# Softmax rows divided on GpSimd ahead of the transposes in layers 2 and 3, and layer 0's transposed tiles copied by ScalarE alone

### What does this kernel compute?

```python
q = (h @ Wq.T).reshape(B, S, 16, 64).transpose(0, 2, 1, 3)
k, v = ...                                   # likewise; 4 kv heads, each repeated 4 times
scores = jnp.einsum('bhqd,bhkd->bhqk', q, k) * 64 ** -0.5
scores = scores + causal                     # -inf above the diagonal
probs = jax.nn.softmax(scores, axis=-1)
out = jnp.einsum('bhqk,bhkd->bhqd', probs, v)
return out.transpose(0, 2, 1, 3).reshape(B, S, 1024) @ Wo.T
```

### What was edited?

In layers 2 and 3, VectorE takes the reciprocal tile by tile, and GpSimd multiplies the exponentials of each row with it in place, in SBUF, ahead of the turns; the turns wait for GpSimd instead of ScalarE. The spreading on TensorE, the tile rT and the multiplication of the output are gone; VectorE copies the output to oT. Scores run three tiles ahead and exponentials two, where it was two and one. In layer 0 all copies of turned blocks are ScalarE's.

```diff
 # layers 2 and 3, GpSimd
-                with pool.Fori(0, B) as b:
-                    ln_pool_rstd(nc, pool, t, b)
+                def normalise(n, i):
+                    wait_apart(pool, t.rinv_done, n * NT + (i + 1))
+                    for h in range(H):
+                        r = (i % SLOTS) * H + h
+                        row = t.sc[:, i % SLOTS, h, 0:(i + 1) * P]
+                        nc.gpsimd.tensor_scalar(row, row, t.rinv[:, r:r + 1], None, ALU.mult).then_inc(t.norm_done, 1)
...
+                    for s in range(NT):
+                        if s + 1 < NT or more:
+                            normalise(*at(n, s + 1))
 # TensorE
                     if c == turns_of[i][0]:
-                        pe.wait_ge(t.exp_done, n * (NT * H) + H * (i + 1))
+                        pe.wait_ge(t.norm_done, n * (NT * H) + H * (i + 1))
...
                         mm.then_inc(t.pv_done, 1)
-                        pe.wait_ge(t.rinv_done, n * PAIRS + (j + 1))
-                        for q in range(2):
-                            for h in range(H):
-                                r = (j % 2) * 2 * H + q * H + h
-                                mm = nc.tensor.matmul(VALUES[half(h), (2 + q) * P:(3 + q) * P],
-                                                      t.rinv[:, r:r + 1].to_broadcast([P, D]), t.ident[:, :],
-                                                      start=True, stop=True)
-                        mm.then_inc(t.spread_done, 1)
...
-                        m, i = at(n, s + 2)
+                        m, i = at(n, s + 3)
 # VectorE
+                def row_scale(n, i):
+                    dve.wait_ge(t.exp_done, n * (NT * H) + H * (i + 1))
+                    at0 = (i % SLOTS) * H
+                    nc.vector.reciprocal(t.rinv[:, at0:at0 + H], t.rsum[:, at0:at0 + H]).then_inc(t.rinv_done, 1)
+
+                def take_output(n, g, j):
+                    dve.wait_ge(t.pv_done, n * PAIRS + (j + 1 + PV0))
+                    nc.vector.tensor_copy(t.oT[:, ds(g * T + j * 2 * P, 2 * P)], VALUES[:, 0:2 * P]).then_inc(t.o_done, 1)
...
                         for c in tr[0:1]:
                             copy(n, c)
-                        if s % 2 == 0 and (s >= 2 or not first):
-                            row_scale(*((n, (s - 2) // 2) if s >= 2 else (n - 1, PAIRS - 1)))
-                        behind = None
+                        if s + 1 < NT or more:
+                            row_scale(*at(n, s + 1))
                         if s % 2 == 0 and (s >= 4 or not first):
-                            behind = (n, g, (s - 4) // 2) if s >= 4 else (n - 1, g - 1, (s + 4) // 2)
-                            spread(behind[0], behind[2])
+                            take_output(*((n, g, (s - 4) // 2) if s >= 4 else (n - 1, g - 1, (s + 4) // 2)))
                         for c in tr[1:2]:
                             copy(n, c)
-                        if behind:
-                            normalise(*behind)
 # ScalarE
-                        m, i = at(n, s + 1)
-                        exp = s + 1 < NT or more
+                        m, i = at(n, s + 2)
+                        exp = s + 2 < NT or more
 # layer 0: VectorE's copies go
-    on = [0 if c % 3 == 0 else 1 for c in range(NTC)]
...
-                        for c in tr[:cut]:
-                            if on[c] == 0:
-                                copy(n, c)
 # layer 0: ScalarE's
                         for c in tr[:cut]:
-                            if on[c] == 1:
-                                copy(n, c)
+                            copy(n, c)
```

More of the change, by code:

```diff
@@ L271, in paired_attention @@
             "low" + tag: ([P, SLOTS * H], F32), "low0" + tag: ([P, SLOTS * H], F32),
-            "rsum" + tag: ([P, SLOTS * H], F32), "rinv" + tag: ([P, 2 * 2 * H], F32), "rT" + tag: ([P, 2 * P], F32),
+            "rsum" + tag: ([P, SLOTS * H], F32), "rinv" + tag: ([P, SLOTS * H], F32),
             "att_out" + tag: ([P, C], F32), "table_in" + tag: ([P, 1], F32)})
-        for n in "hT wbuf qT kT vv sc pT oT mask low low0 rsum rinv rT att_out table_in".split():
+        for n in "hT wbuf qT kT vv sc pT oT mask low low0 rsum rinv att_out table_in".split():
             t[n] = t[n + tag]
         open_sems(nc, ctx, t, f"att{layer}_", LN_SEMS + " w_here unit_done kq_read v_read table_here mask_zero mask_here "
-                  "qk_done ev_done exp_done tr_done copied0 copied1 pv_done rinv_done spread_done rT_done o_done "
+                  "qk_done ev_done exp_done tr_done copied0 copied1 pv_done rinv_done norm_done o_done "
                   "out_done scaled_done x_done")
@@ L332, in _, with start, group, finish @@
                                         channel_multiplier=1).then_inc(t.mask_here, 1)
-                with pool.Fori(0, B) as b:
-                    ln_pool_rstd(nc, pool, t, b)
+                def normalise(n, i):
[4 more added lines that the diff above has]
+                        nc.gpsimd.tensor_scalar(row, row, t.rinv[:, r:r + 1], None, ALU.mult).then_inc(t.norm_done, 1)
+                def start():
+                    ln_pool_rstd(nc, pool, t, 0)
+                    normalise(0, 0)
+                def group(n, g, side, first, last, next_b):
+                    more = not last or next_b is not None
+                    for s in range(NT):
+                        if s + 1 < NT or more:
+                            normalise(*at(n, s + 1))
+                        if next_b is not None and not last and s == 2:
+                            ln_pool_rstd(nc, pool, t, next_b)
+                def finish(b, next_b):
+                    pass
+                over_batches(start, group, finish, pool)
             @block.tensor
@@ L429, in start @@
                         await_unit_read(pe, 0, u)
-                    for i in range(2):
+                    for i in range(3):
                         scores(0, chunks_of[i][0], 0)
@@ L436, in group @@
                         tr = turns_of[s]
-                        m, i = at(n, s + 2)
-                        qk = chunks_of[i] if s + 2 < NT or more else []
-                        qk_side = side if s + 2 < NT else 1 - side
+                        m, i = at(n, s + 3)
+                        qk = chunks_of[i] if s + 3 < NT or more else []
+                        qk_side = side if s + 3 < NT else 1 - side
                         for c in tr[0:2]:
@@ L552, in start @@
                     dve.wait_ge(t.mask_here, 1)
-                    for i in range(2):
+                    for i in range(3):
                         evacuate(0, chunks_of[i][0])
+                    row_scale(0, 0)
                 def group(n, g, side, first, last, next_b):
@@ L591, in finish @@
                     n = b * groups + (groups - 1)
[L592 to L596, removed]
+                    take_output(n, groups - 1, PAIRS - 2)
+                    take_output(n, groups - 1, PAIRS - 1)
                     for i in range(NT):
@@ L632, in start @@
                         unit(0, u, 0, unit_bank(u))
-                    for h in range(H):
-                        exponential(0, 0, h)
+                    for i in range(2):
+                        for h in range(H):
+                            exponential(0, i, h)
                 def group(n, g, side, first, last, next_b):
@@ L742, in latent_attention @@
     NTC = len(turns)
-    on = [0 if c % 3 == 0 else 1 for c in range(NTC)]
-    total = [on.count(e) for e in (0, 1)]
-    def copies_through(c, e):
-        return on[:c + 1].count(e)
     def at(n, i):
@@ L775, in latent_attention @@
         open_sems(nc, ctx, t, "att0_", LN_SEMS + " unit_done rope_read side_read rope_q rope_k table_here mask_zero mask_here "
-                  "qk_done ev_done exp_done tr_done copied0 copied1 pv_done rinv_done spread_done oR_done o_done "
+                  "qk_done ev_done exp_done tr_done copied pv_done rinv_done spread_done oR_done o_done "
                   "out_done biased_done scaled_done x_done")
-        copied = (t.copied0, t.copied1)
         SCORES = [t.ps_s[h // 2][:, (h % 2) * CHUNK:(h % 2 + 1) * CHUNK] for h in range(H)]
@@ L811, in await_bank @@
             else:
[L812 to L816, removed]
+                pe.wait_ge(t.copied, n * NTC + (c + 1 + CP0 - (0 if m is n else NTC)))
         def over_batches(start, group, finish, eng):
@@ L875, in values @@
                 def values(n, i, side, ahead=None):
-                    for e in (0, 1):
-                        pe.wait_ge(copied[e], n * total[e] + (copies_through(turns_of[i][-1], e) + CP0))
+                    pe.wait_ge(t.copied, n * NTC + (turns_of[i][-1] + 1 + CP0))
                     if i in (0, 4):
@@ L955, in finish @@
                     else:
-                        for e in (0, 1):
-                            pe.wait_ge(copied[e], n * total[e] + (total[e] + CP0))
+                        pe.wait_ge(t.copied, n * NTC + (NTC + CP0))
```

(10 more changed lines are left out.)

### Where does the old version spend its time?

One profiled execution on the slowest core, in us unless ns is written; L12 is line 12 of the kernel. 1 busy time (PEld: TensorE's weight loads), 2 busy tenths in 40 slices (PEclk: granted clock), 3 DMA queues, 4 the chain that ended last, 5 costly groups with the idle time before them and its releaser, 6 DMA issues. The chain is left out here.

```text
span 4893.1 us, 96476 instructions
## 1 busy us (share of the span) xinstructions
PE 4294.8 (88%) x33178; PEld 2835.5 (58%) x33178; DVE 2802.9 (57%) x8977; ACT 2279.6 (47%) x5067; POOL 282.3 (6%) x328
## 2 busy tenths in 40 slices
PE   6888888887964799989999999999669999999997
PEld 4555555555733566665565665655445655656655
DVE  5766667664445211116666656666676656566656
ACT  2656566562340233335545545455235445455453
POOL 1111111110040000000000000000210000000000
PEclk8999999998986899999999999999789999999998
DMA  2000000001000000000000000000000000000000
GB/s 67 2 2 2 2 2 2 2 2 44 1 0 0 1 0 0 0 16 8 5 7 6 6 7 7 6 6 4 1 6 7 6 7 5 7 6 7 6 6 18
DMA packets 22151, 35.31 MB, mean 7 GB/s; under 512 B 4314, under 2 KB 18531, under 8 KB 21219
## 3 DMA queue, kind: packets, MB, share of 16 engines
q1 hardware_dynamic: 21730, 29.94, 2.0%
HBM read 27.84 MB, written 2.10 MB: 6 GB/s over the span
## 5 line engine op out<-in xcount | busy, mean ns | idle before, releaser
L615 ACT COPY pT_L<-ps_t 128x512 f32<-128x512 f32 (+1 forms) x640 | 347.1, 542 | 1149.8 <-PE ps_t L379 1143.0
L607 ACT ACTIVATE sc_L<-sc_L,low_L 128x128 f32<-128x128 f32 (+7 forms) x1024 | 789.6, 773 | 32.6 <-DVE low_L L492 22.4
L379 PE MATMUL ps_t<-ident,sc_L 128*128 128x128 f32 x4608 | 665.3, 281 | 30.0 <-issue 10.8
L397 PE MATMUL ps_o<-pT_L,vv_L 128*64 128x256 f32 (+1 forms) x5120 | 610.8, 368 | 84.2 <-DVE oT_L L514 84.2
L379 PEld LDWEIGHTS ps_t<-ident,sc_L 128*128 128x128 f32 x4608 | 501.2, 141 | 269.5 <-issue 183.2
L368 PE MATMUL ps_s<-kT_L,qT_L 64*128 64x512 f32 (+3 forms) x3072 | 639.1, 521 | 1.7 <-issue 1.7
L499 DVE COPY pT_L<-ps_t 128x512 f32<-128x512 f32 (+1 forms) x640 | 406.8, 636 | 332.9 <-PE ps_t L379 309.1
L397 PEld LDWEIGHTS ps_o<-pT_L,vv_L 128*64 128x64 f32 x5120 | 334.7, 136 | 410.0 <-issue 191.0
L486 DVE TENSOR_SCALAR_CACHE_REDUCE sc_L<-ps_s 128x512 f32<-128x512 f32 x512 | 333.3, 689 | 215.3 <-PE ps_s L368 215.3
L1231 PEld LDWEIGHTS ps_o<-f_w,hid_F 128*128 128x128 f32 x3328 | 393.3, 192 | 64.8 <-issue 60.0
L368 PEld LDWEIGHTS ps_s<-kT_L,qT_L 64*128 64x128 f32 x3072 | 254.3, 186 | 282.6 <-issue 231.8
(11 more groups left out here) (335 smaller groups left out, 5723.8 us busy)
## 6 DMA issues: line engine op xcount, KB each, us to landing
wbuf_L<-in_wqkv SPq DMA_DIRECT2D x64, 192.0 KB, 2.4
f_w<-in_f_w SPq DMA_DIRECT2D x2, 2304.0 KB, 11.1
f_w<-in_f_w SPq DMA_DIRECT2D x2, 1024.0 KB, 6.9
out_x<-x SPq DMA_DIRECT2D x4, 512.0 KB, 3.2
wmod<-in_wmod SPq DMA_DIRECT2D x1, 1536.0 KB, 7.0
w_out<-in_w_out SPq DMA_DIRECT2D x2, 512.0 KB, 4.3
cos<-in_cos SPq DMA_DIRECT2D x1, 512.0 KB, 5.0
sin<-in_sin SPq DMA_DIRECT2D x1, 512.0 KB, 6.0
```

The source lines that it names most:

```text
L379: mm = nc.tensor.transpose(TURNED[c % 2][:, (q * H + h) * P:(q * H + h + 1) * P], t.sc[:, i % SLOTS, h, (k + q) * P:(k + q + 1) * P], t.id ...
L397: mm = nc.tensor.matmul(VALUES[half(h), q0:2 * P], t.vv[:, side, k, half(h)], t.pT[:, j % 2, k * H + h, q0:2 * P], start=(k == 0), stop=(k ...
L607: nc.scalar.activation(t.sc[:, i % SLOTS, h, 0:w], t.sc[:, i % SLOTS, h, 0:w], ACT.Exp, bias=t.low[:, r:r + 1], scale=-1.0, accum_out=t.rs ...
L615: nc.scalar.copy(t.pT[:, i // 2 % 2, k * H:(k + m) * H, (i % 2) * P:(i % 2 + 1) * P], TURNED[c % 2][:, 0:m * H * P].rearrange("p (j c) -> ...
```

### How fast was the old version?

| what | value |
|---|---|
| time, median of 3 runs | 4895.76 us (4881.12 to 4896.73) |
| the profiled execution's own time | 4894.92 us |
| its span | 4893.1 us |
| TensorE busy | 4294.8 us (88%) |
| VectorE busy | 2802.9 us (57%) |
| ScalarE busy | 2279.6 us (47%) |
| GpSimd busy | 282.3 us (6%) |
| 50 to 1100 us (layer 0's attention): TensorE, VectorE, ScalarE, GpSimd busy | 896.68, 715.40, 630.46, 148.33 us |
| 3720 to 4200 us (inside layer 3's attention): the same | 460.00, 308.26, 247.80, 3.82 us |
| layers 2 and 3, value products (line 397): TensorE idle ahead of them, for VectorE's oT (line 514) | 84.2 us |
| layers 2 and 3, turned blocks: a VectorE copy (line 499), a ScalarE copy (line 615) | 636, 542 ns mean |

### Faster or slower?

New time over old: 1.0989, so slower.

The changed kernel takes 5375.18 us (median of 4 runs, 5370.73 to 5383.28) against 4895.27 us before: the ratio is 1.0989, 95% interval 1.0965 to 1.1014. It is 480 us slower. The profiled execution took 5383.28 us; its span is 5381.5 us.

The account below looks back on a forecast made before the run. TensorE was taken to set the pace in layers 2 and 3. From 4896 us, less 155 (spreading), less 60 (wait for oT), plus 64 (chain), less 30 (layer 0), came 4715 us, range 4610 to 4850.

Parts of the forecast that it names:

- What the change removes: Layers 2 and 3: removing the spreading on TensorE saves about 155 us, and shorter waits ahead of the value products save 60 us.
- The spreading of row sums: Layers 2 and 3, TensorE: 256 pairs of query tiles at 0.61 us, about 155 us saved, all on TensorE's own path.
- the wait for the output's product: TensorE's wait ahead of the value products for VectorE's product into oT: 60 us of 84 counted as saved.
- the price of the pass: GpSimd's pass over every score row: about 240 ns plus 1.0 ns an element, 2.6 us for both heads of the longest tile.
- The charge for the chain: Turn, copy, reciprocal and GpSimd pass take some 4.1 us inside a 4.9 us step; 1 us a group charged, 64 us.
- The rival: GpSimd's pass at tensor-tensor rate, 1142 ns for 512 elements: half the steps stall, about 5000 us; chance of slower 0.11.
- Layer 0's part: Layer 0: ScalarE takes all copies of turned blocks, shortening TensorE's waits for VectorE; 30 us saved.

### Why the prediction of 4715 us was wrong

The main cause: the change put a slow GpSimd pass on TensorE's path, in an order that makes it wait for the turns of the tile before. A row of 1024 columns takes 2.84 us, and a tile has two rows; in seven of a group's eight steps the next tile's pass waited for a reciprocal that stood on VectorE behind a copy of turns which had themselves waited for the pass over the tile before. With passes over one column, and everything else as changed, the kernel took 4708 us, 180 us faster than before; with whole rows it takes 480 us more than before. So the length of the passes, in this order, costs 660 us. Nearly 80% of it is TensorE waiting (526 us more ahead of the turns), and the rest is TensorE working slower: the same products take 148 us longer, and its granted clock over layers 2 and 3 is 0.93 instead of 0.99, a mean of the levels 1.2 and 2.4 GHz.

Point by point:

- **What the change removes was named rightly and priced too high.** The spreading of row sums was said to be worth 155 us, all on TensorE's path, and the wait for the output's product 60 us of 84. Both are nearly gone, and the wait fell from 84.2 to 12.0 us. But the kernel with one-column passes is only 180 us faster than before, of which 58 are layer 0's: some 120 us in layers 2 and 3 where 215 were counted. TensorE's busy time fell by 103 us and not by 155, because the row of the spreading also counts time in which neighbouring products ran. Its waits fell by 20 us and not by 60, because 46 us of new ones stand ahead of the turns.
- **The step that failed first is the price of the pass.** GpSimd's pass was put at 240 ns and 1.0 ns a column, from a memset and from a tensor-scalar over 8 columns, 2.6 us for both heads of the longest tile. Measured are some 280 ns and 2.50 ns a column, 5.66 us for that tile and 1752 us in all. The row of the memset has no input; it was no bound for an operation that reads one. The trace before had the nearer row, a tensor-tensor with 1142 ns for 512 columns, and the prediction used it only for its way to slower; even that is less than the 1562 ns that the pass takes for 512. Neither the operand nor VectorE explains the pace: with a constant as factor the slope is 2.50 ns as well, and a pass that ran while VectorE stood still was no shorter. The Trainium skill says in GPSIMD Engine Reference, section Engine selection, of elementwise work that "1-input is roughly line-rate"; this trace disagrees for this instruction, with 1.56 us for 512 columns on GpSimd beside 0.69 us for VectorE's copy of as many, and the measurement decides.
- **The charge for the chain was too small on its own account.** The prediction saw the chain of turn, copy, reciprocal and pass, put all but the pass at 1.46 us, compared the sum with the mean step of 4.9 us and charged 64 us. With GpSimd passing over half of each row, at 1.25 ns a column of the row, the kernel took 4893 us: 185 us above the one-column kernel, and no faster than before. There, in a step in which TensorE waited 1.80 us, the chain without the pass took 2.64 us: VectorE's copy took the later turns and stood behind evacuations. Those passes are still some 20% longer than the assumed ones; a straight line between the two runs puts the assumed pace at about 4850 us, 140 us of cost instead of 64. That is an estimate, and no run shows it: by it the assumed pace alone would have given a time near the upper end of the stated range, or somewhat less, and not 4715 us.
- **How much is the order, how much the pace.** The same passes with the reciprocal issued ahead of the copy took 5153 us; with the reciprocal moved on to a place between two evacuations, 4961 us, 74 us above the kernel before. So some 406 of the 660 us come back by moving an instruction of 0.16 us, and about 254 us remain. How much of those is the passes' length and how much is still order stays open. In that last kernel the passes over 768 and 1024 columns follow the earlier ones with hardly a gap, which speaks for length; but in one group TensorE waited 2.10 us for the pass over 896 columns, whose reciprocal came 1.57 us after its exponentials. Exponentials still further ahead were not tried.
- **The rival was named and underpriced.** The way to slower was a pass at the tensor-tensor's pace, with 4.6 us for the longest tile, 5 to 6 us lost in a group and about 5000 us in all. It came about and went further: 5.66 us for that tile, and the 660 us are 10 us a group. The rival also added no price for TensorE's clock: after a stall of 3.6 us the granted clock was 0.67 over the next 5.2 us, and a projection of 1.02 us took 1.92 us.
- **Layer 0's part was right in kind and too small.** 30 us were forecast for giving all of layer 0's copies to ScalarE; alone that takes the kernel from 4888.15 to 4830.58 us, 58 us less. Without VectorE's copies, TensorE's wait ahead of the projections fell from 57.7 to 15.2 us and that ahead of the scores from 41.2 to 30.8 us; ScalarE, 73% busy there now (718 of 990 us), takes the copies, and the 15.2 us that are left are for them.

### What carries over to other kernels?

Price a new operation by the nearest row that reads and writes as much, and let that price be the likeliest case, not the rival; here even that row was short by a quarter. Do not count a row of overlapping products as time saved in full: 155 us of them were 103 us of TensorE's busy time. When a step's work goes through another engine, follow the circle back to the instruction that starts it: if what starts the next pass waits for the result of the last one, the engine cannot run ahead, however idle it is, and one small instruction in the wrong place can cost more than the work. Put into such a chain whatever stands in front of its instructions on their engines, and compare it with each step and not with the mean.

### What was not expected of the hardware?

A GpSimd tensor-scalar in float32 took 2.50 ns a column of 128 partitions, with a factor from memory and with a constant alike, and some 280 ns besides; a factor from memory adds 72 ns an instruction. With one input it was slower than a tensor-tensor with two: 1562 against 1142 ns for 512 columns, 2842 against 2348 ns for 1024. Its length did not vary in what was run: 2842 to 2847 ns in the mean for 1024 columns in three kernels that start it at different times, and 2.53 us for 896 columns with VectorE idle throughout.
